# A transformer kernel on eight cores: identity products placed between the second normalisation's waits, and taken from the full attention's beginning

## The chip, the cores and the metric

The kernel runs on all 8 cores of one Trainium2 chip. Each core has a matrix engine (TensorE, PE in the profile; its weight loads are listed as PEld), a vector engine (DVE), a scalar engine (ACT), a general engine (POOL) and a sync engine (SP) that issues transfers. TensorE's clock has two levels here, 1.2 and 2.4 GHz; the profile lists the granted clock as a share of the upper one (0.50 and 1.00). The metric is the device time in microseconds of the slowest core; lower is better.

## The reference

Two transformer layers on x, 4 sequences of 1024 rows of 128 channels:

```
x = L0_attn_x
xn = _layernorm(x, axis=-1)
x = x + _L0_attn_ref(xn, ...) + _L0_ffn_ref(xn, ...)     # causal attention, 16 heads of 64
xn = _layernorm(x, axis=-1)
x = x + _L1_attn_ref(xn, ...) + _L1_ffn_ref(xn, ...)     # full attention, 16 heads of 8; 6 local layers
...
qkv = x @ w_qkv.T                                        # L1_attn
q, k, v = jnp.split(qkv, 3, axis=-1)
q = q * cos + rotate_half(q) * sin
k = k * cos + rotate_half(k) * sin
attn = jax.nn.softmax(jnp.einsum('bhqd,bhkd->bhqk', q, k) / math.sqrt(hd), axis=-1)
```

The local layers are six rounds of windowed attention and a gated feed-forward layer.

## The kernel before

Two cores share a sequence and nothing passes between cores. A core goes through stages, each a block of five instruction streams (one for each engine) that ends with all engines waiting for each other: load, first normalisation, causal attention, second normalisation (`norm1_phase`), full attention (`full_attention_phase`), local layers, output. Inside a stage the streams run on their own and are tied by semaphores. The order of TensorE's pieces in the full attention is a list written out by hand.

**Second normalisation.** Eight tiles of 128 rows are handled in two groups of four (g = 0 and 1, NT = 4). DVE first moves the rows into the order that this core wants: one multiplication of all rows (L738, semaphore `kept`), then two additions (L695, semaphore `turned`, 1 and 2). After the first addition it takes the statistics of group 0 (L700, L703, semaphore `var_done`), after the second those of group 1. POOL turns variances into reciprocal roots (L758, L760, semaphore `rstd_done`), DVE normalises (L708, `xn_done`), TensorE transposes the four tiles of a group (`flip`, L777), ACT copies them out of PSUM (L798, `xT_done`). TensorE then projects: queries and keys of all eight tiles (L786, 256 columns each; the float32 product of a tile is two matmul records), then the values (L790, 128 columns each). When queries and keys of a group are there, DVE rotates the first heads (L721 to L723) and splits them into three bfloat16 parts (L727 to L735), first group 0, then group 1. DVE's L735 of group 1 is its last instruction of the stage. ACT copies the other heads (L804) and the values (L807). POOL clears the staging tiles of the next stage meanwhile (L763 to L769).

**Full attention.** POOL and DVE copy the first heads' parts into a staging tile (L977, six copies each). TensorE transposes them (L1136): piece R1 (5 tiles, row operand) and piece C (8 tiles, column operand), which share a PSUM bank, so that C also waits for ACT's copy of R1 (L1213). When C is copied too, the pieces F0 to F19 of the first pair of heads follow (L1089, 512 columns of scores each), and DVE reduces each to a row maximum (L1168). DVE's L1172 closes a pair, and POOL's L1047 takes its result at once. `steps` runs through the hand-written order.

`keep_busy` is a helper that issues products of the identity with itself, 256 bfloat16 columns each, into a PSUM bank that nobody reads before it is written anew. Before the change, its only use in the code shown here is ahead of the full attention's pieces: 16 products (L1140; the matmul itself is L47).

Of the kernel before, what the change touches and what calls it, by code (L numbers as in the profile page):

```python
# [41 lines left out]
def keep_busy(pe, keep, bank, count):  # L42


    ones = keep.identb[:].rearrange("p (a c) -> p a c", a=1)
    for k in range(count):
        pe.matmul(bank[:, 0:2 * P], keep.identb[:], ones.broadcast_to([P, 2, P]), start=True, stop=True)  # L47
# [93 lines left out]
NT = 4  # L141
# [505 lines left out]
def norm1_phase(nc, keep):  # L647
# [3 lines left out]
    with ExitStack() as ctx:  # L651
# [13 lines left out]
        ps = m.ps("n1_ps", [P, 8, 512])  # L665
        T_BANK, Q_BANK, V_BANK = 0, 2, 6
        loaded = m.sem("n1_loaded")
        kept, turned = m.sem("n1_kept"), m.sem("n1_turned")
        stats_done, var_done, var_eps, rstd_done = (m.sem("n1_" + x) for x in ("stats_done", "var_done", "var_eps", "rstd_done"))
# [4 lines left out]
        def qk_of(g):  # L674

            return ps[:, Q_BANK + 2 * g:Q_BANK + 2 * g + 2, :].rearrange("p b (t h d) -> p (b t) h d", t=2, d=L1_HD)
# [5 lines left out]
        with nc.Block() as block:  # L682

            @block.sync
            def _(sp):
                sp.dma_start(wqkv[:], keep.dram["l1_w"]).then_inc(loaded, 16)
                sp.dma_start(keep.cos1[:], keep.dram["l1_cos"]).then_inc(loaded, 16)
                sp.dma_start(keep.sin1[:], keep.dram["l1_sin"]).then_inc(loaded, 16)
                sp.wait_ge(loaded, 48)
# [81 lines left out]
            @block.tensor  # L771
            def _(pe):

                def flip(g):
                    pe.wait_ge(xn_done, g * NT + NT)
                    for j in range(NT):
                        last = pe.transpose(ps[:, T_BANK + g, j * P:(j + 1) * P], xn[:, g, j, :], keep.ident[:])  # L777
                    last.then_inc(transposed, 1)

                flip(0)  # L780
                flip(1)
                pe.wait_ge(loaded, 48)
                for g in range(GROUPS_):
                    pe.wait_ge(xT_done, g + 1)
                    for j in range(NT):
                        last = pe.matmul(qk_of(g)[:, j].rearrange("p h d -> p (h d)"), xT[:, g, j * P:(j + 1) * P], wqkv[:, 0:2 * DIM], start=True, stop=True)  # L786
                    last.then_inc(mm_done, 1)
                for g in range(GROUPS_):
                    for j in range(NT):
                        last = pe.matmul(ps[:, V_BANK + g, j * P:(j + 1) * P], xT[:, g, j * P:(j + 1) * P], wqkv[:, 2 * DIM:], start=True, stop=True)  # L790
                    last.then_inc(vm_done, 1)
# [123 lines left out]
def full_attention_phase(nc, keep):  # L915
# [12 lines left out]
    with ExitStack() as ctx:  # L928
# [12 lines left out]
        ps = m.ps("fa_ps", [P, 8, 512])  # L941
        S_BANK, Z_BANK = 0, 7
        sem = lambda name: m.sem("fa_" + name)
# [11 lines left out]
        def steps(eng, do, order):  # L955

            for piece, n in fa_sequence(order):
                do(n, n % 4, piece)
# [20 lines left out]
        with nc.Block() as block:  # L979
# [84 lines left out]
            def _(pe):  # L1064
# [72 lines left out]
                                                stage[:, s, side, t].rearrange("p k c -> p (k c)"), keep.identb[:])  # L1137
                        last.then_inc(operand_mm[piece], 1)

                keep_busy(pe, keep, ps[:, S_BANK], 16)  # L1140
                steps(pe, do, (FA_TENSOR_HEAD, FA_TENSOR, FA_TENSOR_TAIL))
                pe.wait_ge(w_loaded, 16)

# [850 lines left out]
```

## Time and profile before

| what | value |
|---|---|
| time, median of 3 runs | 1049.9 us (1049.04 to 1052.45) |
| the profiled execution's own time | 1051.32 us |
| its span, slowest core (core 4) | 1049.5 us |
| spans of the 8 cores | 1041.3 to 1049.5 us |
| PE busy, DVE busy, ACT busy, POOL busy (core 4) | 91%, 78%, 68%, 41% |
| mean granted clock of core 4 | 0.963 |

The span runs from the first to the last instruction of a core; the rest of the own time lies around it. Each core has a clock that is granted to it alone and a count of microseconds from its own start, so that a stage begins at another time on another core. The busy share of PE is modelled from the start of pipelined products and can be read as busy when products only follow each other closely.

### The profile page before, as it was taken

Reading aid. Unit: us, or ns where it says so; the run is one execution under the profiler, and the core shown is the slowest. Engines: PE = TensorE matmul, PEld = TensorE weight load, DVE = VectorE, ACT = ScalarE, POOL = GpSimd, SP = SyncE. Lnnn points to the kernel's source line nnn. Section 1 sums busy time; section 2 is a strip of 40 time slices with the busy share of each in tenths; the row PEclk is TensorE's granted clock in tenths of the full one; section 3 lists DMA queues with packets and bytes.
Section 4 is the critical chain, followed back from the end, with each engine's and each line's share of the span. In section 5 each row is a group of like instructions: output and inputs, shape, how many; then the busy total and the mean of one; then the engine's idle time right before and its main releaser. Section 6 shows DMA issues by size and latency. Waiting matters only on the chain. (4 is left out here: it accounts for less than half of the span.)

```text
span 1049.5 us, 33769 instructions; the slowest of 8 cores (1041.3 to 1049.5 us)
## 1 busy us (share of the span) xinstructions
PE 953.8 (91%) x13315; PEld 625.9 (60%) x13315; DVE 819.6 (78%) x1606; ACT 714.7 (68%) x1390; POOL 435.0 (41%) x647
## 2 busy tenths in 40 slices
PE   1799999999985799998899999999999998999984
PEld 0456665666654234333467676777777676766773
DVE  4577787778775788880898989999999898989842
ACT  1576777677761278885567777777778686777763
POOL 2000000000002544303896767677777676666610
PEclk9899999999998599998899999999999999999996
DMA  4000000000000212200232334343433343413110
GB/s 111 1 1 1 2 1 2 1 2 1 2 1 11 68 56 74 73 4 1 52 97 62 98 87 109 86 120 88 109 85 105 85 107 85 107 49 84 45 46 14
DMA packets 47495, 55.86 MB, mean 53 GB/s; under 512 B 12654, under 2 KB 26732, under 8 KB 47340
## 3 DMA queue, kind: packets, MB, share of 16 engines
q1 hardware_dynamic: 47340, 53.71, 19.5%
q8 instruction: 107, 1.75, 0.7%
q14 instruction: 48, 0.39, 0.1%
HBM read 20.91 MB, written 0.33 MB: 20 GB/s over the span
## 5 line engine op out<-in xcount | busy, mean ns | idle before, releaser
L1552 POOL TENSOR_TENSOR lo_rot<-lo_by_cos,lo_by_sin 128x512 f32<-128x512 f32 x120 | 152.2, 1278 | 88.9 <-DVE lo_by_sin L1768 88.9
L758 POOL TENSOR_SCALAR n_var<-n_meanvar 128x4 f32<-128x4 f32 x2 | 0.8, 382 | 305.7 <-DVE n_meanvar L703 305.7
L1658 PE MATMUL lo_ps<-lo_wqk,lo_xT 128*128 128x512 f32 x240 | 119.5, 617 | 3.2 <-ACT lo_xT L1840 1.6
L1168 DVE TENSOR_REDUCE fa_row_max<-fa_ps 128x1 f32<-128x512 f32 x160 | 101.8, 685 | 23.9 <-PE fa_ps L1089 23.0
L613 ACT ACTIVATE ca_prob<-ca_ps,ca_neg_max 128x256 f32<-128x256 f32 (+7 forms) x128 | 93.9, 740 | 35.0 <-DVE ca_neg_max L556 35.0
L1575 POOL TENSOR_TENSOR lo_unit<-lo_rot,lo_rnorm 128x1024 f32<-128x1024 f32 x60 | 112.9, 1903 | 2.2 <-POOL lo_rnorm L1567 0.2
L1844 ACT ACTIVATE lo_square<-lo_ps 128x512 f32<-128x512 f32 x120 | 72.5, 606 | 43.2 <-PE lo_ps L1658 43.1
L1766 DVE TENSOR_TENSOR lo_by_cos<-lo_ps,lo_tables 128x512 f32<-128x512 f32 x120 | 81.7, 681 | 20.0 <-ACT lo_square L1844 20.0
L1203 ACT ACTIVATE fa_prob<-fa_ps 128x640 f32<-128x640 f32 x128 | 82.8, 704 | 14.3 <-PE fa_ps L1099 9.8
L516 PE MATMUL ca_ps<-ident,ca_prob 128*128 128x128 f32 x576 | 85.1, 282 | 5.7 <-issue 2.7
L516 PEld LDWEIGHTS ca_ps<-ident,ca_prob 128*128 128x128 f32 x576 | 63.2, 142 | 44.7 <-issue 31.6
L556 DVE TENSOR_REDUCE ca_neg_max<-ca_ps 128x2 f32<-128x256 f32 (+3 forms) x64 | 86.9, 1358 | 2.2
L505 PE MATMUL ca_ps<-ca_colT,ca_rowT 64*128 64x512 f32 (+3 forms) x384 | 78.3, 520 | 6.2 <-ACT ca_prob L613 6.1
L1668 PEld LDWEIGHTS lo_ps<-ident,lo_unit 128*128 128x128 f32 x480 | 57.1, 144 | 33.4 <-issue 25.9
L1772 DVE TENSOR_REDUCE lo_sumsq<-lo_square 128x8 f32<-128x512 f32 x120 | 73.5, 670 | 0.0
L528 PE MATMUL ca_ps<-ca_probT,ca_val 128*64 128x256 f32 (+1 forms) x640 | 69.3, 363 | 0.9 <-DVE ca_probT L563 0.9
L1668 PE MATMUL lo_ps<-ident,lo_unit 128*128 128x128 f32 x480 | 64.0, 278 | 3.2 <-POOL lo_unit L1575 3.1
L1875 ACT COPY lo_vrows<-lo_ps 128x512 f32<-128x512 f32 x60 | 34.8, 587 | 45.3 <-PE lo_ps L1663 43.5
L1658 PEld LDWEIGHTS lo_ps<-lo_wqk,lo_xT 128*128 128x128 f32 x240 | 41.7, 194 | 38.2 <-issue 32.4
L563 DVE COPY ca_probT<-ca_ps 128x512 f32<-128x512 f32 x80 | 50.6, 632 | 14.5 <-PE ca_ps L516 14.5
L1663 PE MATMUL lo_ps<-lo_wv,lo_xT 128*128 128x512 f32 x120 | 60.2, 600 | 0.0
L1089 PE MATMUL fa_ps<-fa_colT,fa_rows 64*128 64x512 bf16 x160 | 56.3, 429 | 3.5 <-ACT fa_colT L1213 1.8
(184 smaller groups left out, 2188.0 us busy)
## 6 DMA issues: line engine op xcount, KB each, us to landing
lo_vblocks<-lo_vrows SPq DMA_DIRECT2D x180, 128.0 KB
lo_vblocks<-lo_vrows SPq DMA_DIRECT2D x120, 64.0 KB
lo_wqk<-in_Wqk SPq DMA_DIRECT2D x48, 128.0 KB, 3.0
lo_wv<-in_Wv SPq DMA_DIRECT2D x24, 128.0 KB, 2.9
lo_wo<-in_Wo SPq DMA_DIRECT2D x24, 128.0 KB, 2.6
lo_w<-in_W SPq DMA_DIRECT2D x12, 170.5 KB
l_wqkv<-in_l_w SPq DMA_DIRECT2D x3, 512.0 KB, 10.0
ff_shifted<-y_mid SPq DMA_DIRECT2D x30, 31.8 KB
```

The source lines that it names most:

```text
L505: last = pe.matmul(sc[:, h, k:e], rowT[par][r, t * P:(t + 1) * P], colT[par][r, k:e], start=True, stop=True)
L516: last = pe.transpose(ps[:, T_BANK + g % 2, k * P:(k + 1) * P], prob[:, (TILES * n + t) % 3, h, j * P:(j + 1) * P], keep.ident[:])
L556: dve.tensor_reduce(neg_max[:, t, :], sc[:, :, 0:(t + 1) * P], AX.X, ALU.max, negate=True).then_inc(max_done, 1)
L613: last = act.activation(prob[:, (TILES * n + t) % 3, h, 0:(t + 1) * P], sc[:, h, 0:(t + 1) * P], ACT.Exp, bias=neg_max[:, t, h:h + 1], acc ...
L1168: dve.tensor_reduce(row_max[:, s, t, k, half:half + 1], shared(piece, n), AX.X, ALU.max).then_inc(reduced, 1)
L1203: act.activation(prob[:, j % 2, :, half * HALF_Q:(half + 1) * HALF_Q], ps[:, S_BANK + 2 * (u % 2):S_BANK + 2 * (u % 2) + 2, 0:HALF_Q], ACT ...
L1552: pool.tensor_tensor(rot[:, g].rearrange("p h d -> p (h d)"), by_cos[:, g], by_sin[:, g], ALU.add).then_inc(rot_done[g], 1)
L1575: pool.tensor_tensor(unit[:, a:b].rearrange("p c h d -> p (c h) d"), rot[:, a:b].rearrange("p c h d -> p (c h) d"), rnorm[:, s, 8 * a:8 * ...
L1658: pe.matmul(bank, tokens, wqk[ls][:, col:col + 512], start=True, stop=True).then_inc(qk_mm[c], 1)
L1668: last = pe.transpose(bank[:, j * P:(j + 1) * P], c[:, j * P:(j + 1) * P], keep.ident[:])
L1766: dve.tensor_tensor(oc, src, table(0, 0, LOC_HD), ALU.mult).then_inc(rot_parts[g], 1)
L1772: dve.tensor_reduce(sumsq[:, s, 8 * g:8 * g + 8], square[:, g].rearrange("p (h d) -> p h d", d=LOC_HD), AX.X, ALU.add).then_inc(sumsq_done ...
```

## The change

Sixteen identity products ahead of the full attention's first piece go. In the second normalisation, ahead of the first transposition, TensorE now waits for five signals of DVE and POOL that it didn't wait for before, and issues 6, 8, 5, 8 and 7 identity products (34 in all) behind them, into the bank that the values' projection uses later.

```diff
@@ -777,6 +777,9 @@
                         last = pe.transpose(ps[:, T_BANK + g, j * P:(j + 1) * P], xn[:, g, j, :], keep.ident[:])
                     last.then_inc(transposed, 1)
 
+                for sem, value, count in ((kept, 1, 6), (turned, 1, 8), (var_done, NT, 5), (turned, 2, 8), (rstd_done, 1, 7)):
+                    pe.wait_ge(sem, value)
+                    keep_busy(pe, keep, ps[:, V_BANK, :], count)
                 flip(0)
                 flip(1)
                 pe.wait_ge(loaded, 48)
@@ -1137,7 +1140,6 @@
                                                 stage[:, s, side, t].rearrange("p k c -> p (k c)"), keep.identb[:])
                         last.then_inc(operand_mm[piece], 1)
 
-                keep_busy(pe, keep, ps[:, S_BANK], 16)
                 steps(pe, do, (FA_TENSOR_HEAD, FA_TENSOR, FA_TENSOR_TAIL))
                 pe.wait_ge(w_loaded, 16)
```

The helper that both places call:

```
def keep_busy(pe, keep, bank, count):
    ones = keep.identb[:].rearrange("p (a c) -> p a c", a=1)
    for k in range(count):
        pe.matmul(bank[:, 0:2 * P], keep.identb[:], ones.broadcast_to([P, 2, P]), start=True, stop=True)
```

## Rows read from the trace of the kernel before

**Rows 1.** Spans and mean granted clock of two cores.

```profile
core 0: 1048.1 us, clock 0.967
core 4: 1049.5 us, clock 0.963
```

**Rows 2.** Timeline of core 4, 325 to 335: start, length, engine, line, operation.

```profile
324.39 0.75 DVE L738 TENSOR_SCALAR xq<-xres,turn 128x1024 f32<-128x1024 f32 x1 [1.27 <-PEq L632]
...
325.18 0.88 DVE L695 SCALAR_TENSOR_TENSOR xq<-xres,turn,xq 128x640 f32<-128x640 f32 x1
...
330.30 1.12 PE L777 MATMUL n_ps<-ident,n_xn 128*128 128x128 f32 x4 [7.91 <-DVE n_xn L708]
...
331.88 1.12 PE L777 MATMUL n_ps<-ident,n_xn 128*128 128x128 f32 x4 [0.46 <-DVE n_xn L708]
...
332.79 2.77 PE L786 MATMUL n_ps<-n_wqkv,n_xT 128*128 128x256 f32 x6
```

**Rows 3.** Timeline of core 4, 335 to 345.

```profile
335.34 0.99 POOL L765 MEMSET fa_val<- 128x512 f32 x2
...
336.53 0.42 DVE L721 TENSOR_TENSOR n_by_cos<-n_ps,l_cos 128x256 f32<-128x256 f32 x1 [4.70 <-PE n_ps L786]
...
338.14 1.95 PE L790 MATMUL n_ps<-n_wqkv,n_xT 128*128 128x128 f32 x16
...
341.72 0.42 DVE L735 TENSOR_TENSOR qk<-n_rest,qk 128x256 bf16<-128x256 f32 x1
...
342.45 1.24 POOL L977 COPY fa_stage<-qk 128x80 bf16<-128x80 bf16 x6 [5.77 <-POOLq L682]
...
342.47 2.67 PE L47 MATMUL fa_ps<-identb 128*128 128x256 bf16 x16 [2.38 <-PEq L682]
```

**Rows 4.** Timeline of core 4, 345 to 352.

```profile
344.93 0.74 PE L1136 MATMUL fa_ps<-identb,fa_stage 128*128 128x128 bf16 x5
...
349.37 3.08 DVE L1168 TENSOR_REDUCE fa_row_max<-fa_ps 128x1 f32<-128x512 f32 x5 [5.56 <-PE fa_ps L1089]
```

**Rows 5.** Stretches of core 4: engines' busy time, granted clock, DMA share, GB/s.

```profile
322.00:324.00 2.00, 0.39 (x4) 0.20 (x2) 0.69 (x1) 0.00 (x0) 0.00 (x0) 1.00 0.00 0
...
326.00:328.00 2.00, 0.00 (x0) 0.00 (x0) 1.90 (x11) 0.00 (x0) 0.50 (x1) 0.59 0.25 70
...
336.00:338.00 2.00, 2.00 (x9) 1.67 (x9) 1.41 (x5) 0.62 (x1) 0.62 (x5) 0.85 0.00 0
...
342.00:344.00 2.00, 1.53 (x12) 1.34 (x13) 1.49 (x7) 0.00 (x0) 1.55 (x9) 0.86 0.16 37
...
370.00:372.00 2.00, 2.00 (x19) 0.52 (x15) 1.29 (x2) 1.51 (x3) 0.00 (x0) 0.81 0.30 55
```

**Rows 6.** TensorE's instructions of L786, core 4: durations in ns, first and last start.

```profile
L786 PE MATMUL n_ps<-n_wqkv,n_xT x16: 379/610/635, 332.8 to 337.9; 128*128 128x256 f32 x16
```

**Rows 7.** Timeline of core 0, 340 to 351.

```profile
343.58 1.91 PE L47 MATMUL fa_ps<-identb 128*128 128x256 bf16 x16 [2.16 <-PEq L682]
...
345.32 0.44 PE L1136 MATMUL fa_ps<-identb,fa_stage 128*128 128x128 bf16 x5
...
349.06 2.48 DVE L1168 TENSOR_REDUCE fa_row_max<-fa_ps 128x1 f32<-128x512 f32 x4 [4.16 <-PE fa_ps L1089]
```

**Rows 8.** Stretches of core 0, as in rows 5.

```profile
344.00:346.00 2.00, 1.76 (x19) 1.44 (x17) 0.90 (x5) 0.20 (x1) 2.00 (x13) 1.00 0.09 25
...
372.00:374.00 2.00, 2.00 (x22) 0.78 (x18) 1.42 (x3) 1.60 (x3) 0.00 (x0) 0.92 0.29 61
```

**Rows 9.** Core 2: timeline of the products, and a stretch behind them.

```profile
342.51 3.01 PE L47 MATMUL fa_ps<-identb 128*128 128x256 bf16 x16 [2.54 <-PEq L682]
...
346.00:348.00 2.00, 0.66 (x9) 0.46 (x8) 0.00 (x0) 1.12 (x2) 2.00 (x5) 0.86 0.98 206
```

**Rows 10.** POOL's take-over of the second pair's maxima: core 0, then core 4.

```profile
379.02 0.23 POOL L1047 CAST fa_stage<-fa_max_of 128x10 bf16<-128x10 f32 x1 [11.55 <-DVE fa_max_of L1172]
...
378.57 0.23 POOL L1047 CAST fa_stage<-fa_max_of 128x10 bf16<-128x10 f32 x1 [10.77 <-DVE fa_max_of L1172]
```

## Prediction, made before the change was run

> **What bounds the kernel now.** I read the spans of the cores first [rows 1]: core 4 is the slowest (1049.5 us), core 0 ends 1.4 us earlier. Nothing passes between cores, so the time follows the slowest one, and a gain counts only as far as the next core has it too. Then I read the timeline of the stage that is changed and of the beginning of the next one [rows 2 to 4], and beside it the granted clock in short stretches [rows 5]. The reader is to see three things.
>
> First, TensorE stands still while DVE reorders, takes statistics and normalises. Its last products of the causal attention end at about 322.4 (0.39 us of work in 322 to 324), the next one starts at 330.30, when DVE has the first group normalised [rows 2, 5]. In that hole the clock falls: 0.59 over 326 to 328 means that it was high for 0.36 us, so it fell at 326.4.
>
> Second, the projection then runs mostly at the low level, and DVE waits 4.70 us for its first half [rows 3]. The clock comes back at 336.6 (0.85 over 336 to 338). With 16 records, the first starting at 332.79 and the last at 337.9, of which 3.8 us low and 1.3 us high [rows 6], the distance is 0.427 us low and 0.214 us high: 3.81/0.427 + 1.3/0.214 = 15.
>
> Third, the stage's end is DVE's: from its first rotation (336.53) to the end of its last instruction (341.72 + 0.42 = 342.14) it works without a hole worth naming, and the next stage starts 0.3 us later [rows 3]. So the chain is: DVE's normalisation of group 1, flip(1), half of the projection, DVE's rotation and splitting, barrier, staging copies, R1, C, first F, DVE's row maxima, one after the other.
>
> **The change, part by part.**
>
> *The waits and the 34 products.* All five signals come before flip(0) could start anyhow: the last of them is the first group's root, on which DVE's normalisation waits too. Behind the added waits only flip(0) and what follows it are queued on TensorE. A product takes 0.109 us at the high level (core 0: 16 in 1.91, the last one some 0.27 long [rows 7]) and about 0.22 at the low one (core 2: 3.01 for 16, of which the first 0.6 us are like core 0's [rows 9]). The first six start at about 325.2 behind L738 and end at 325.9; the next eight start at 326.1, after the first L695 [rows 2].
>
> I don't expect these few to hold the clock at 326.4. The row that is nearest: at the beginning of the full attention, core 4's clock fell at 343.4 (0.86 over 342 to 344), when the 16 products had been running for a microsecond behind a pause of 2.38 us [rows 3, 5]. Core 0's products, behind a like pause of 2.16 us, ran at the high level to their end and beyond [rows 7, 8], so it can go either way. Here 0.9 us of products would have run by 326.4, behind a pause of 2.8, less than core 4's. So I take the fall as it is. About 9 of the 34 are done by then; the other 25 go at 0.22 at first, back to back, and that lifts the clock: core 2's 16 products and five transposes lifted it at 346.5 (0.86 over 346 to 348), 4.0 us after they began [rows 9]; the projection lifted it 3.8 us after it began [rows 2, 5]. From 326.1 that gives about 330.0. By then 3.6 us at 0.22 have made 16 more; the last 9 go at 0.11 in 1.0 us. So flip(0) starts at 331.0 in place of 330.30. That costs nothing as long as flip(1) decides: it waits for DVE's second group until 331.88 whatever TensorE does [rows 2], and the four transposes of flip(0) fit into the 0.9 us before it. Without that cover each microsecond more would be one of the path.
>
> *The projection at the high level.* From flip(1) to the projection it is 0.91 us now (332.79 - 331.88); at half the spacing of its four transposes I take 0.65, so the projection starts at 332.5. Eight records at 0.214 for 0.427 make 7 x 0.213 = 1.5 less, the last one's own length 0.25 less (379 for 635 ns [rows 6]). Sum 2.0 us: DVE starts at 334.5 for 336.53. The second half ends at 332.5 + 15 x 0.214 + 0.5 = 336.2, and DVE asks for it only at 334.5 + 2.8 = 337.3 (half of its 5.6 us), so DVE's chain is whole and moves by 2.0. The values' 16 records, 1.95 us [rows 3], end at 338.1 and ACT's copies follow DVE as before. Nearest bound below: POOL's clears end at 336.3 or so and now lie beside DVE's first splitting; two of them are 0.5 us each [rows 3]. If one holds a DVE instruction up, 0.5 is lost. The Trainium skill, SBUF, "Who interferes with whom", says that a DVE copy or cast in a two-port mode and a POOL instruction shut each other out for a whole instruction; by it the sum would be 1.5 instead of 2.0. I take 2.0, as only the last half microsecond clear can meet a cast. The next stage begins at 340.4.
>
> *The 16 products go.* R1 needs only POOL's six copies, 1.24 us after the start of the stage. On core 4 R1 starts 2.46 us after the products' start (344.93 - 342.47), because the products take that long [rows 3, 4]; without them 1.3. That is 1.16 us. On core 2 it is more, 1.5 (its products took 3.01), on core 0 less, 0.44 (345.32 - 343.58 = 1.74) [rows 7, 9]. From R1 to DVE's first row maximum it is 4.44 us on core 4 (349.37 - 344.93) at the low level, and 3.74 on core 0, which had R1 and C at the high one: 0.7 us are at stake. TensorE now ends the values at 338.1 and has nothing until 341.7, so the low level is the likelier one for R1 and C, as core 4 has it now. I book 1.16 for core 4, and for core 0 0.44 less up to 0.7 for the lost level.
>
> The Trainium skill, TensorE: Matmul & The Clock Gate, "Why this matters for your kernels", warns of pauses between bursts of products, after which the engine is back at the half level; it speaks against taking the 16 away. By it core 0 loses the 0.7; the trace has core 0's high level only behind the 16 products [rows 8].
>
> *Further on.* During the first pair DVE's row maxima set the pace (five in 3.08 us) and the level doesn't matter. It does at the clock's rise, 370.8 on core 4 (0.81 over 370 to 372), 21.4 us behind DVE's first maximum; on core 0 372.3 (0.92 over 372 to 374), 23.2 us behind [rows 4, 5, 7, 8]. The second pair's maxima are taken over 29.20 us after the first maximum on core 4 and 29.96 on core 0 [rows 10]: 1.8 us of a later rise cost 0.76. All of core 4's work comes 3.2 us earlier. I take it that the rise, which the denser work of the second pair brings, moves along to within some tenths; core 0's shows that it can lag by two.
>
> **Sum.** Core 4: 2.0 + 1.16 = 3.2. Core 0: 2.0 + 0.44 - 0.3 (part of the level) + up to 0.7 (its late rise may come right) = 2.1 to 2.8, and it had 1.4 in hand. So core 4 stays the slowest: span 1046.3, own time 1051.32 - 3.2 = 1048.1. The profiled execution is 1.4 us above the median of the runs; the same 3.2 from 1049.9 gives **1046.7 us**. What changes by 0.3% (3.15 us) or less can't be told from no change in this kernel.
>
> **Rivals.**
> 1. *The clock's rise in the full attention doesn't move along.* It stays at 370.8 on core 4, now 24.6 us behind the first maximum, 3.2 later: 3.2 x 0.76/1.8 = 1.3 given back; 1048.0. For it: core 0's rise was late already. Chance 0.2.
> 2. *The first pieces of the full attention get the high level too.* If the values' products hold it across the pause, core 4 has core 0's 3.74 us: 0.7 more, 1046.0. For it: core 0; against: a pause of 3.6 us. Chance 0.15.
> 3. *The products don't do what they are for:* the clock comes back only when it did, and the projection stays low. Then only the 1.16 is left, 1048.7. For it: products of an identity are mostly zeros. Against: core 2, where they lifted the clock. Chance 0.1.
> 4. *Slower.* The 34 run at 0.22 and the level is low until the stage's end. The last 25 end at 326.4 + 25 x 0.22 = 331.9, flip(0) and flip(1) follow with 1.0 us each, the projection starts near 334.1 and ends at 341.1 (15 x 0.427 + 0.635), the values at 344.6 (16 x 0.22), ACT's last copy at 345.2: the next stage starts at 345.5 for 342.45, 3.0 later, less 1.16: 1.9, and the time is 1049.9 + 1.9 = 1051.8. It decides from the point where the values end after some 342.7, over 4 us later than forecast. Against it: rows 5 and 9, where under 4 us of dense work lifted the clock. Chance 0.04.
>
> **How the numbers follow.** Forecast 0.51, rivals 0.2, 0.15, 0.1 and 0.04. The forecast's own range is 1045.9 to 1047.5, from the 0.5 of the clears and from core 0. The border of faster by over 0.3%, 1046.75, cuts it in half: 0.26 of it plus rival 2 and a remainder, 0.43; slower by over 0.3% (1053.05) is reached only by rival 4 with something added, 0.03; the rest, 0.54, is within 0.3%. The range of 8 in 10 reaches from 1045.2 (rival 2, with some of the runs' spread of 1049.04 to 1052.45) to 1048.9 (rival 3).
>
> **What would show it.** Right: granted clock 1.00 from before 331 through the projection; L786 mostly at about 0.38 us; DVE's L721 10.1 us behind L738 (now 12.1); the next stage's copies 16.0 behind L738 (now 18.1); R1 1.3 us behind them; first maximum 5.7 behind them (now 6.9). Wrong: the clock is at 0.50 at 333; flip(1) waits for TensorE and not for DVE; a rise more than 23 us behind the first maximum; or another core than 4 that has the last word with less gain.

## The result, and the profile after

The changed kernel takes 1046.55 us (median of 20 runs) against 1049.8 us (20 runs of the kernel before, timed beside it). The ratio is 0.9971, with a 95% interval of 0.9960 to 0.9982: a gain of 0.29%, 3.0 us, small but clear of no change (3.25 us in the medians). The forecast was 3.2 us and 1046.7 us. In some executions, whatever the kernel, pairs of cores are granted a lower clock and take longer (two of the 20 here, 1128.07 and 1165.68 us, and most executions of the experiments, those behind their own three ratios too), so this ratio leaves such executions out, and mean spans and late markers below are those of the "used cores", with a mean granted clock of 0.957 or more. The profiled execution itself took 1046.43 us for 1051.32, 4.9 us less; why that is more than 3.2 stands further down.

Spans of two cores of the changed kernel; core 1 is the slowest of the eight now:

```profile
core 1: 1044.6 us, clock 0.966
...
core 4: 1042.9 us, clock 0.969
```

The timeline of core 4 from 324 to 348, the rows that answer to [rows 2 to 4] (lines move by 3 behind the first edit and by 2 behind the second):

```profile
324.22 0.76 DVE L738 TENSOR_SCALAR xq<-xres,turn 128x1024 f32<-128x1024 f32 x1 [1.27 <-PEq L632]
...
325.03 5.82 PE L47 MATMUL n_ps<-identb 128*128 128x256 bf16 x34 [2.81 <-DVE xq L738]
...
330.69 0.60 PE L777 MATMUL n_ps<-ident,n_xn 128*128 128x128 f32 x4
...
331.71 0.66 PE L777 MATMUL n_ps<-ident,n_xn 128*128 128x128 f32 x4 [0.42 <-DVE n_xn L708]
...
332.20 3.62 PE L789 MATMUL n_ps<-n_wqkv,n_xT 128*128 128x256 f32 x16
...
334.21 0.42 DVE L721 TENSOR_TENSOR n_by_cos<-n_ps,l_cos 128x256 f32<-128x256 f32 x1 [2.56 <-PE n_ps L789]
...
336.33 0.46 DVE L733 CAST qk<-n_rest 128x256 bf16<-128x256 f32 x1
...
339.59 0.43 DVE L735 TENSOR_TENSOR qk<-n_rest,qk 128x256 bf16<-128x256 f32 x1
340.32 1.24 POOL L980 COPY fa_stage<-qk 128x80 bf16<-128x80 bf16 x6 [3.67 <-POOLq L682]
...
341.61 0.71 PE L1139 MATMUL fa_ps<-identb,fa_stage 128*128 128x128 bf16 x5 [4.00 <-POOL fa_stage L980]
...
346.02 2.48 DVE L1170 TENSOR_REDUCE fa_row_max<-fa_ps 128x1 f32<-128x512 f32 x4 [4.35 <-PE fa_ps L1092]
```

Count everything from DVE's L738, which stands at the beginning of the stage. The projection takes 3.62 us for its 16 records and starts 7.98 us behind L738 (8.40 before). The first rotation comes at 9.99 (12.14). The staging copies come at 16.1 (18.1), R1 1.27 behind them (2.46), the first row maximum at 21.80 (24.98). That is 3.18 us of gain up to the full attention's first maximum.

The granted clock of core 4 in the stretches that answer to [rows 5]:

```profile
326.00:328.00 2.00, 2.00 (x11) 1.43 (x12) 1.93 (x11) 0.00 (x0) 0.61 (x2) 0.56 0.18 40
328.00:330.00 2.00, 2.00 (x13) 1.49 (x11) 1.97 (x12) 0.00 (x0) 1.71 (x3) 0.58 0.00 0
338.00:340.00 2.00, 0.00 (x0) 0.00 (x0) 1.85 (x5) 1.78 (x3) 0.00 (x0) 0.98 0.00 0
366.00:368.00 2.00, 2.00 (x18) 0.45 (x14) 0.66 (x3) 1.36 (x3) 0.00 (x0) 0.70 0.01 3
```

The helper is called `keep_busy`, but on this core the products don't keep the clock up. It falls at 326.3 (0.56 over 326 to 328), as it did before at 326.4, while the products run; the products go on at the low level and bring it back at 329.7 (0.58 over 328 to 330), where it used to come back at 336.6. It falls again at 339.9, in the pause behind the values, so R1 and C run low. In the full attention it returns at 367.2, 21.2 us behind the first maximum (21.4 before).

POOL takes the second pair's maxima, core 4, beside [rows 10]:

```profile
375.23 0.23 POOL L1050 CAST fa_stage<-fa_max_of 128x10 bf16<-128x10 f32 x1 [10.77 <-DVE fa_max_of L1174]
```

That is 29.21 us behind the first maximum, before 29.20: the gain is still whole there, 51.0 us behind L738 for 54.2.

One core has less of it. On core 0 (timeline from 318 to 338) a cast of DVE's splitting lies beside POOL's clear of the value tiles:

```profile
320.36 0.75 DVE L738 TENSOR_SCALAR xq<-xres,turn 128x1024 f32<-128x1024 f32 x1 [1.28 <-PEq L632]
...
331.30 0.98 POOL L765 MEMSET fa_val<- 128x512 f32 x2
331.66 0.77 DVE L729 CAST qk<-n_rot 128x256 bf16<-128x256 f32 x1
...
334.90 0.29 DVE L729 CAST qk<-n_rot 128x256 bf16<-128x256 f32 x1
...
336.74 1.23 POOL L980 COPY fa_stage<-qk 128x80 bf16<-128x80 bf16 x6 [4.11 <-POOLq L682]
```

The same instruction takes 0.77 us beside the clear and 0.29 us without it, and the copies come 16.4 us behind L738 in place of 16.1. On core 4 it goes the other way round: the first cast takes 0.31 us and the clear beside it 1.13 us for both tiles in place of 0.98, and then the second cast (L733), beside POOL's small fills (L768, L769), takes 0.46.

### The profile page after: what moved, and what is told of

Same layout as the page of the kernel before. It is cut to its first block and busy times, and to the rows that moved or that the text cites. A ratio compares the mean times of both kernels' runs of the same rounds, so it can differ in the third digit from the quotient of the medians.

```text
span 1044.6 us, 33805 instructions; the slowest of 8 cores (1038.7 to 1044.6 us)
## 1 busy us (share of the span) xinstructions
PE 953.4 (91%) x13333; PEld 624.8 (60%) x13333; DVE 820.0 (78%) x1606; ACT 715.7 (69%) x1390; POOL 434.3 (42%) x647
```

## The experiments

The other kernels were run to read distances within a core. Their times decide nothing: the three ratios on record (34 products only 1.0189, doubled 1.0117, tuned for the second time 1.0151) have intervals 2.3 to 3.2% wide, for effects of 0.3% or less. All distances are microseconds. The staging copies are DVE's here, which start 0.02 us behind POOL's. "Second pair" is POOL's L1047 (L1050) of the second pair.

| kernel | first rotation behind L738 | staging copies behind L738 | R1 behind copies | first maximum behind copies | first maximum behind L738 | second pair behind first maximum | second pair behind L738 |
|---|---|---|---|---|---|---|---|
| before (core 4) | 12.14 | 18.08 | 2.46 | 6.90 | 24.98 | 29.20 | 54.2 |
| changed (core 4) | 9.99 | 16.12 | 1.27 | 5.68 | 21.80 | 29.21 | 51.0 |
| 34 products only (cores 1, 5) | 9.99 | 16.11 | 3.2 to 3.3 | 6.86 | 22.97 | 30.07 | 53.0 |
| removal only (core 6) | 12.12 | 18.06 | 1.27 | 5.68 | 23.74 | 29.71 | 53.5 |
| last three lots (core 4) | 9.99 | 16.12 | 1.27 | 5.68 | 21.80 | 29.22 | 51.0 |
| last three lots (core 6) | 11.20 | 17.14 | 1.27 | 5.42 | 22.56 | 30.12 | 52.7 |
| doubled (core 0) | 11.69 | 17.63 | 1.27 | 5.42 | 23.05 | 30.08 | 53.1 |
| doubled (core 1) | 13.35 | 19.29 | 1.27 | 5.68 | 24.97 | 29.22 | 54.2 |
| clears later (core 0) | 9.99 | 15.95 | 1.27 | 5.68 | 21.63 | 29.21 | 50.8 |
| held, 22 + 8 products (core 7) | 9.98 | 16.11 | 1.26 | 4.79 | 20.90 | 29.46 | 50.4 |
| held and clears later (core 6) | 9.98 | 16.08 | 1.26 | 4.80 | 20.88 | 29.48 | 50.4 |
| tuned, 16 + 8 and clears later (core 3) | 9.98 | 15.94 | 1.27 | 4.80 | 20.74 | 29.63 | 50.4 |

What is left further on shows in a marker of the local layers, ACT's first copy of `zT` (L1879; L1881 in the changed kernel), and in the mean spans. The standard error of a mean span is 0.4 to 1.0 us.

| kernel | L1879 behind L738, used cores of the profile | mean span (used cores of all runs), beside it the kernel before |
|---|---|---|
| before | 212.6 to 213.8 on seven cores, 210.8 on core 0 | |
| changed, first profile and its 20 runs | 209.4 to 209.9 on 8 | 1040.2 (152) |
| changed, again | 209.6 to 210.0 on 4 | 1041.0 (32), before 1044.3 (44) |
| changed, third | 209.7 to 210.7 on 8 | 1040.7 (28), before 1043.0 (50) |
| 34 products only | 211.4 to 214.2 on 6 | 1043.8 (32), before 1043.8 (56) |
| removal only | 211.1, 211.4 on 2 | 1045.1 (30), before 1043.8 (56) |
| last three lots | 209.6 to 209.9 on 4, 211.6 and 211.8 on 2 | 1043.0 (24), before 1043.8 (56) |
| doubled | 212.5 to 216.0 on 4 | 1045.3 (26), before 1043.8 (56) |
| clears later | 209.5 to 209.7 on 6 | 1040.2 (26), before 1042.8 (62) |
| clears later, again | 209.4, 209.5 on 2 | 1041.4 (32), before 1044.3 (44) |
| held | 212.5, 212.7 on 2 | 1042.8 (36), before 1042.8 (62) |
| held and clears later | 212.1 to 214.3 on 6 | 1042.3 (40), before 1042.8 (62) |
| tuned | 211.7 to 212.8 on 6 | 1043.5 (38), before 1044.3 (44) |
| tuned, again | 211.5 to 212.5 on 4 | 1042.3 (20), before 1043.0 (50) |

**One part alone: the 34 products, the 16 stay.**

```diff
+                keep_busy(pe, keep, ps[:, S_BANK], 16)
                 steps(pe, do, (FA_TENSOR_HEAD, FA_TENSOR, FA_TENSOR_TAIL))
```

> The 34 products are there, the 16 at the full attention's beginning stay. My theory (two separate gains, each on DVE's chain): the copies of the full attention begin 16.1 us behind L738 as in the changed kernel (18.1 before), the clock is at 1.00 from about 5.4 us behind L738; R1 begins 1.7 us behind the copies if the level holds through the 16 products, 2.2 to 2.8 if it falls during them; the first row maximum 5.5 to 6.9 us behind the copies. Time 1.7 to 2.0 us below the kernel before, ratio 0.9981 to 0.9984. Rival (the gain is mostly that of the removed products, the projection's is given back at the barrier): copies still begin 18 us behind L738 and the ratio is 1.000. A second rival: the 16 products now find the clock high and cost nothing more than their 1.9 us, so that almost the whole 3.1 us is there: ratio 0.997.

Core 0, timeline from 328 to 346, then POOL's take-over of the second pair, then two stretches:

```profile
337.27 3.41 PE L47 MATMUL fa_ps<-identb 128*128 128x256 bf16 x16 [2.96 <-PEq L682]
...
340.51 0.44 PE L1139 MATMUL fa_ps<-identb,fa_stage 128*128 128x128 bf16 x5
...
344.12 2.48 DVE L1171 TENSOR_REDUCE fa_row_max<-fa_ps 128x1 f32<-128x512 f32 x4 [5.53 <-PE fa_ps L1092]
```

```profile
374.19 0.23 POOL L1050 CAST fa_stage<-fa_max_of 128x10 bf16<-128x10 f32 x1 [11.66 <-DVE fa_max_of L1175]
```

```profile
366.00:368.00 2.00, 2.00 (x17) 0.46 (x10) 0.99 (x3) 1.10 (x2) 0.00 (x0) 0.58 0.22 59
```

The stage's gain is there (copies at 16.4 on core 0, at 16.1 on the cores of the table), and it gets through the barrier. Where the expectation failed is the 16: the pause before them is 2.96 us now and the clock falls before they begin, so they take 3.41 us and push R1 to 3.2 us behind the copies (2.46 before). The first maximum gains 2.0 us over the kernel before. Of these, 0.86 are lost again by the second pair (30.07 in place of 29.21): the clock's rise comes at 367.7 (0.58 over 366 to 368), 23.6 us behind the first maximum. So 1.1 is left at that place; in the mean spans nothing of it can be seen (1043.8 for both). It is my first rival of the prediction, in a kernel where it does happen.

**The other part alone: the 16 go, no product is added.**

```diff
-                keep_busy(pe, keep, ps[:, S_BANK], 16)
                 steps(pe, do, (FA_TENSOR_HEAD, FA_TENSOR, FA_TENSOR_TAIL))
```

> The 16 products go, the 34 are not added. My theory: the second normalisation is as before (copies 18.1 us behind L738), R1 starts 1.27 us behind the copies and the first row maximum 5.4 to 5.7 behind them, in place of 6.6 to 6.9: 1.1 us on most cores, ratio 0.9988 to 0.9991. Together with the kernel that has the 34 alone the two make the 3.1 us of the change. Rival (the 16 hold the level that R1 and C need): the first maximum comes no earlier than 6.5 us behind the copies and the ratio is 1.000 or above.

The first maximum gains 1.2 us (23.74 behind L738), with R1 and C low, 5.68 behind the copies on most cores. Half a microsecond of it goes again by the second pair, whose maxima are taken 29.5 to 29.85 us behind the first maximum, and the mean span shows no gain (1045.1 beside 1043.8, a difference within 1.3 standard errors). At the first maximum the parts add up to the change (2.0 + 1.2 for 3.2). At the second pair they don't: 1.1 + 0.7 against 3.2. What makes the difference is the rise of the clock. Counted from L738 it comes at 46.0 to 46.8 us in the kernel before and with either part alone, and at 42.6 to 43.3 in the changed kernel's first profile: it stays near its old time when the work moves by 1 or 2 us and moves along when the work moves by 3.2.

**Fewer products: only the last three lots.**

```diff
-                for sem, value, count in ((kept, 1, 6), (turned, 1, 8), (var_done, NT, 5), (turned, 2, 8), (rstd_done, 1, 7)):
+                for sem, value, count in ((var_done, NT, 5), (turned, 2, 8), (rstd_done, 1, 7)):
```

> Only the lots behind the statistics of group 0, the second addition and the root stay (5, 8 and 7 products), the first two (6 and 8) go. In the changed kernel the first two didn't keep the clock up: it fell about 2 us behind L738 all the same. If they are of no use, this kernel does what the changed one does: DVE's first rotation 10.0 us behind L738, ratio 0.997. My theory: they are needed for the clock's return, which wants dense work from early on. Without them the return is later, beyond the start of the projection at 8 us behind L738, on most cores near 8.8 us: the projection's first records run at 0.43 us, its first rotation comes 10.3 to 10.8 us behind L738, 0.3 to 0.8 us of the 2.0 are lost, ratio 0.9973 to 0.9980. At worst the return is where it was before (12.2 us behind) and all 2 us are lost, ratio 0.999.

It splits the cores. Three of them do all that the changed kernel does. On the other five the 20 products run at 0.22 us to their end, both transpositions follow behind them, and 1.2 us is lost at the first rotation. Core 4 first, then core 6:

```profile
319.75 0.76 DVE L738 TENSOR_SCALAR xq<-xres,turn 128x1024 f32<-128x1024 f32 x1 [1.27 <-PEq L632]
...
322.81 3.63 PE L47 MATMUL n_ps<-identb 128*128 128x256 bf16 x20 [5.06 <-DVE n_meanvar L703]
...
329.74 0.42 DVE L721 TENSOR_TENSOR n_by_cos<-n_ps,l_cos 128x256 f32<-128x256 f32 x1 [2.56 <-PE n_ps L789]
```

```profile
324.82 0.75 DVE L738 TENSOR_SCALAR xq<-xres,turn 128x1024 f32<-128x1024 f32 x1 [1.27 <-PEq L632]
...
327.87 4.45 PE L47 MATMUL n_ps<-identb 128*128 128x256 bf16 x20 [5.05 <-DVE n_meanvar L703]
...
332.11 1.91 PE L777 MATMUL n_ps<-ident,n_xn 128*128 128x128 f32 x8
...
336.02 0.43 DVE L721 TENSOR_TENSOR n_by_cos<-n_ps,l_cos 128x256 f32<-128x256 f32 x1 [3.78 <-PE n_ps L789]
```

```profile
332.00:334.00 2.00, 2.00 (x11) 1.72 (x9) 0.24 (x1) 0.79 (x2) 1.70 (x1) 0.53 0.00 0
```

On core 6 the clock is back at 333.9 (0.53 over 332 to 334), 9.1 us behind L738, in the changed kernel it is 5.5. The loss is larger than the 0.3 to 0.8 that I had expected, because I had only counted the projection's slow records and not that the products, at half the pace, hold up both transpositions. The first two lots don't hold the clock on most cores; they bring its return forward in time for flip(0), on every core of the three profiles of the changed kernel.

**More products: each lot doubled.**

```diff
+                for sem, value, count in ((kept, 1, 12), (turned, 1, 16), (var_done, NT, 10), (turned, 2, 16), (rstd_done, 1, 14)):
```

> Each of the five lots doubled: 68 products. Theory: with 12 by the first addition and 16 behind it TensorE is busy without a hole from 0.8 us behind L738, the clock may stay up on some cores, but even at the high level 68 products take 7.4 us and end 8.2 us behind L738, at the low level in part 9 to 10. Both transpositions then wait for the products and not for DVE: flip(0) starts at 8.2 to 10 us behind L738, the projection 1.6 us later at 9.5 to 11.5 (8.0 in the changed kernel), the first rotation at 11.5 to 13.5. Time 1.5 to 3.5 us above the changed kernel, ratio to the kernel before 0.9985 to 1.0005. Rival (a held clock is worth more than the wait): no later than the changed kernel, 0.997.

Core 0, whose clock now stays high through the stage, and core 1, where it falls for a time:

```profile
324.03 7.60 PE L47 MATMUL n_ps<-identb 128*128 128x256 bf16 x68 [2.81 <-DVE xq L738]
331.47 1.04 PE L777 MATMUL n_ps<-ident,n_xn 128*128 128x128 f32 x8
334.91 0.42 DVE L721 TENSOR_TENSOR n_by_cos<-n_ps,l_cos 128x256 f32<-128x256 f32 x1 [4.26 <-PE n_ps L789]
```

```profile
321.57 9.26 PE L47 MATMUL n_ps<-identb 128*128 128x256 bf16 x68 [2.81 <-DVE xq L738]
330.67 1.04 PE L777 MATMUL n_ps<-ident,n_xn 128*128 128x128 f32 x8
334.11 0.43 DVE L721 TENSOR_TENSOR n_by_cos<-n_ps,l_cos 128x256 f32<-128x256 f32 x1 [5.93 <-PE n_ps L789]
```

Products ahead of a piece are free only as long as that piece waits for something else. Here eight transposes wait for the products, and the first rotation comes 1.7 us (core 0) or 3.4 us (core 1) later than in the changed kernel. A clock that doesn't fall in this stage (core 0) is worth less than the queue that it takes. This is the bound of the forecast's cover: with 34 the products ended 0.6 us behind the old start of flip(0) and 1.0 us ahead of flip(1).

**The casts beside the clears.**

```diff
                 pool.memset(keep.stage[:], 0.0).then_inc(keep.stage_cleared, 1)
+                pool.wait_ge(lo_done, 1)
                 for s in range(2):
                     pool.memset(keep.val[s][:], 0.0).then_inc(keep.stage_cleared, 1)
```

> The changed kernel, with POOL waiting for DVE's splitting of group 0 to end before it clears the two value tiles. In the changed kernel a cast of DVE (L729 or L733) that lay beside POOL's clear L765 took 0.46 to 0.77 us in place of 0.29. My theory (the clears hold the casts up): all casts of L729 and L733 take 0.29 to 0.31, DVE's chain from the first rotation to the last splitting takes 5.61 us as before (5.81 and 6.10 now), and the copies of the full attention begin 15.95 us behind L738 (16.1 to 16.4 now). Gain 0.15 to 0.45 us over the changed kernel, ratio to the kernel before 0.9966 to 0.9970. Rival (casts are late because of ACT's read of the same bank, or of TensorE's writes): the cast stays at 0.46 or more and nothing moves. Danger: the clears now end 13 to 14 us behind L738; were they later than 15.8, they would hold the stage's end.

> The changed kernel with POOL's two value clears behind DVE's splitting of group 0. Its first maximum came 21.65 us behind L738 where the changed kernel had 21.8, and 22.08 on a core where a cast lay beside a clear. The slowest core sets the time: 0.15 to 0.4 us below the changed kernel, too little to tell by time, ratio to the kernel before 0.9966 to 0.9969.

Core 0 of the first of the two runs:

```profile
331.68 0.30 DVE L729 CAST qk<-n_rot 128x256 bf16<-128x256 f32 x1
332.47 0.29 DVE L733 CAST qk<-n_rest 128x256 bf16<-128x256 f32 x1
...
333.28 0.99 POOL L766 MEMSET fa_val<- 128x512 f32 x2 [1.90 <-DVE qk L735]
```

The clear L766 (L765) takes 0.99 us for both tiles, which is its length in the kernel before, and both casts of group 0 are back at 0.29 to 0.30. The copies come 15.94 to 15.98 us behind L738 on all 16 cores of the two runs; in the two more runs of the changed kernel (below) they come at 16.1 on nine cores and at 16.4 on seven. So the clears cost 0.15 us on one kind of core and 0.45 on the other. A gain of this size can't be told by time or span.

**The level through R1, C and the first F.**

```diff
                     last.then_inc(vm_done, 1)
+                keep_busy(pe, keep, ps[:, T_BANK, :], 22)
...
+                keep_busy(pe, keep, ps[:, S_BANK], 8)
                 steps(pe, do, (FA_TENSOR_HEAD, FA_TENSOR, FA_TENSOR_TAIL))
```

> The changed kernel with 22 more identity products behind the values' projection and 8 ahead of the full attention's first piece. They fill the pause of 4.0 us in which TensorE has nothing. My theory: the clock stays at 1.00 through R1, C and the first F; the 22 end before DVE's last instruction of the stage and the 8 (0.9 us) before POOL's copies (1.27), so they cost nothing; the first row maximum comes 4.8 to 5.1 us behind the copies in place of 5.68. Gain 0.6 to 0.9 us over the changed kernel, ratio to the kernel before 0.9962 to 0.9966. Rival (the level between here and the first maxima does not matter): 5.68 as now, 0.997. Rival on the other side: the clock falls behind R1 nevertheless, and the 8 run at 0.22 and push R1 to 1.8 us behind the copies: 0.9975.

> Both edits at once: POOL's later clears and the 30 products around the stage's end. If the two gains are separate parts of one chain, the sum holds: copies 15.95 us behind L738, first maximum 4.8 to 5.1 behind them, 20.8 to 21.0 behind L738 in place of 21.8. Gain about 0.9 us over the changed kernel, ratio to the kernel before 0.9958 to 0.9963. Rival: the clock's rise in the second pair of heads doesn't come earlier with the work, so that the maxima of the second pair come 30 us and not 29.2 behind the first maximum, and all is given back.

Both do it: first maximum 4.80 us behind the copies for 5.68, 0.88 less. The eight products are done before the copies are, so R1 still begins at 1.27. The 22 end a little behind DVE: copies at 16.08 even with later clears. And a part is given back: the second pair comes 29.25 to 29.7 us behind the first maximum (29.2 in the changed kernel). More is lost later, as the next kernel shows.

**Tuned: later clears, 16 products behind the values, 8 ahead of R1.**

> Later clears, 16 identity products behind the values' projection in place of 22, and 8 ahead of the full attention's first piece. With 22 the copies began 16.08 us behind L738 with later clears, 0.13 later than without these products, so the 22 ended a little behind DVE. With 16: copies 15.95 us behind L738, R1 1.27 and first maximum 4.80 us behind the copies (5.68 in the changed kernel), 20.75 behind L738. The second pair's maxima come 29.2 to 29.6 us behind the first, since the clock's rise comes at 20.5 to 21 us behind the first maximum or later: 50.0 to 50.4 behind L738 for 51.0 in the changed kernel. Gain 0.6 to 1.0 us over the changed kernel, ratio to the kernel before 0.9960 to 0.9964. Rival: the rise comes later in proportion and nothing is left at the second pair, 0.9970.

> The kernel with later clears and products around the stage's end once more. First maximum 20.75 us behind L738, second pair's maxima 50.35 behind it for 51.0 in the changed kernel: 0.65 us below the changed kernel, ratio to the kernel before 0.9964. A core whose clock is low when the stage begins, as one was in the run before, loses 0.5 of this.

Core 3 of the first of the two runs: timeline from 317 to 342, then POOL's take-over, then a stretch.

```profile
331.42 1.91 PE L47 MATMUL n_ps<-identb 128*128 128x256 bf16 x16
...
334.14 1.32 DVE L982 COPY fa_stage<-qk 128x128 bf16<-128x128 bf16 x6 [0.32 <-PEq L682]
...
335.41 0.45 PE L1141 MATMUL fa_ps<-identb,fa_stage 128*128 128x128 bf16 x5 [0.23 <-POOL fa_stage L982]
...
338.94 3.68 DVE L1173 TENSOR_REDUCE fa_row_max<-fa_ps 128x1 f32<-128x512 f32 x6 [3.48 <-PE fa_ps L1094]
```

```profile
368.57 0.23 POOL L1052 CAST fa_stage<-fa_max_of 128x10 bf16<-128x10 f32 x1 [11.21 <-DVE fa_max_of L1177]
```

```profile
360.00:362.00 2.00, 2.00 (x18) 0.41 (x14) 1.29 (x2) 1.33 (x3) 0.00 (x0) 0.65 0.18 66
```

The first maximum comes 20.74 us behind L738, 1.06 less than in the changed kernel; the clock's rise, at 361.4 (0.65 over 360 to 362), lags 22.5 us behind it, and the second pair's maxima come 29.63 behind it and 50.4 behind L738. That is 0.65 us better than the changed kernel at the second pair and 3.8 better than the kernel before. On one core of the 16 the first rotation came only at 10.51 us, since the clock was low as the stage began; on three others the clock fell 18.7 us behind L738, and the first maximum came at 21.24 to 21.28.

The lead does not last. TensorE of core 3 about 200 us behind L738, the same place on core 4 of the changed kernel, and ACT's first copy of `zT` on both (core 3, then core 4):

```profile
514.28 1.47 PE L1694 MATMUL lo_ps<-lo_kT,lo_qT 64*32 64x64 f32 x128
518.13 1.82 PE L1668 MATMUL lo_ps<-lo_wv,lo_xT 128*128 128x512 f32 x2 [2.39 <-issue]
...
530.43 1.07 ACT L1884 COPY lo_zT<-lo_ps 128x512 f32<-128x512 f32 x2 [0.17 <-PE lo_ps L1721]
```

```profile
521.95 1.61 PE L1691 MATMUL lo_ps<-lo_kT,lo_qT 64*32 64x64 f32 x128
523.49 1.12 PE L1665 MATMUL lo_ps<-lo_wv,lo_xT 128*128 128x512 f32 x2
...
534.09 1.07 ACT L1881 COPY lo_zT<-lo_ps 128x512 f32<-128x512 f32 x2 [0.17 <-PE lo_ps L1718]
```

TensorE stands still for 2.39 us, waiting for nothing that the profile names, and its clock falls at 518.4 (0.61 over 518 to 520), just as it goes on; in the changed kernel the same products follow each other at once. ACT's copy comes 212.2 us behind L738 for 209.9. All 18 used cores of the held, both and tuned kernels have such a hole of 2.0 to 2.7 us, which ends 199.6 to 201.8 us behind L738 (on 15 of them the clock falls within 1.3 us of its end). None of the 28 used cores of the changed kernel and of the later clears has one, and the mean spans of these two kernels are 1.6 to 2.6 us lower beside them. So the version is worse than the changed kernel, as far as mean spans tell, and its gain at the second pair is no gain of the kernel. What TensorE waits for in the hole stays open. In the held kernel, with 30 instead of 24 products more, the hole lies ahead of another instruction (L1693). The doubled kernel has one too (four of four cores), and so have two of the six cores with the 34 products only. That it has to do with the length of TensorE's program is a guess, which no run tests.

**The changed kernel, twice more.**

> The changed kernel itself, beside the next two on the same chip. By the distances within a core (first maximum 21.8 us behind L738 for 24.9 before, the second pair's 51.0 for 54.2) its time is 3.1 us lower, ratio 0.9970. Rival (the profile's 4.9 us is the true size, and the second half of the kernel gains as well): 0.9953.

> The changed kernel once more, for the time beside the next one. Distances within a core: first maximum 21.8 us behind L738 (22.1 where a cast lies beside a clear), the second pair's 51.0. Ratio to the kernel before 0.9970.

In all 12 used cores the first maximum comes 21.8 or 22.1 us behind L738 and the second pair's 51.0 to 51.3. The mean spans are 3.2 and 2.3 us below those of the kernel before beside them, with a standard error of the difference of 0.8 and 0.9. The 3.2 us are not an accident of one execution. No new ratio came of these runs. On one used core of each (core 1, core 3) the clock didn't fall in the stage at all, and flip(0) came at 5.91; the first rotation still came at 9.98.

## Why the prediction was right, and where it was not

**The fall, the return and flip(0).** Forecast: fall at 326.4 all the same, return about 330.0, flip(0) at 331.0. Measured on core 4: 326.3, 329.7 and 330.69 (6.47 us behind L738, for 5.91 before). The delay of flip(0) cost nothing, since flip(1) waited for DVE at 7.49 as before. The doubled lots show what this cover was worth. The fourth rival (low level to the stage's end) needed the opposite: the values ended 13.4 us behind L738, before 15.7.

**The projection.** Forecast: start at 332.5, first rotation at 334.5, 2.0 us sooner. Counted from L738 it was 2.15 us sooner (9.99 for 12.14).

**DVE's chain behind it.** Here a term was mis-sized. I took the chain as whole at 5.61 us and booked 2.0 at the stage's end. It took 5.81 on core 4 and 6.1 on core 0 because of the cast beside the clear, so the stage's end gained 1.96 and 1.67. The bound of 0.5 that I had named held it, but I gave as my reason that only the last half microsecond of clear could meet a cast; it did, for 0.15 on one kind of core and 0.45 on the other. The page on SBUF of the Trainium skill ("Who interferes with whom": a DVE copy or cast in a two-port mode and a POOL instruction shut each other out) would have had 1.5. The trace agrees with its rule, 0.77 for 0.29 us beside the clear, and the moved clears put it back to 0.30. Nearly its full price, 0.45, was met on core 0 alone in the first profile, and on seven of 16 cores in the next two.

**The 16 products.** Forecast 1.16 on core 4: R1 at 1.3 behind the copies (1.27), low level for R1 and C, first maximum 5.7 (5.68). Right on core 4. On core 0 the low level came as said, but the sum booked only 0.3 of its 0.7: the first maximum was 5.70 behind the copies for 5.50, so this part lost 0.2 there, and the stage's end gave 0.33 less than booked. The sum still came out, 2.3 us at the second pair against 2.1 to 2.8, because core 0's late rise came right and gave 0.85 (29.11 for 29.96). These are misses that cancel. The second rival (a high level through R1 and C on core 4) did not come. The Trainium skill's warning about pauses between bursts (TensorE: Matmul & The Clock Gate, "Why this matters for your kernels") was met as well: the level fell in the pause at 339.9, and holding it is worth 0.88 us at the first maximum, as the kernel with 22 and 8 products shows (I had put 0.7 on it), and nothing at the end of the kernel, by the mean spans.

**The rise in the full attention.** Forecast: moves along. It did in the changed kernel, 21.2 us behind the first maximum. But the reason that I gave, that denser work brings it, is not enough. With the products alone the first maximum moved by 2.0 and the rise came 23.6 behind it, with the tuned version it came 22.5 behind it. The rise does not move in proportion to the work, and a shift of 3.2 happens to fit it: that the gain arrived whole was luck in this step. The rival of 0.2 was undervalued as a mechanism: it took part of the gain in the kernels with one part alone and in the tuned one.

**The slowest core and the size.** I had written that a change of 0.3% or less can't be told from none; with 20 runs of each kernel 0.29% could. I forecast that core 4 stays the slowest. It was core 1 in the profiled execution. From the first maximum to its end core 4 took 700.1 us before and 696.9 after, core 1 697.0 before and 699.9 after; the eight cores lie between 693.5 and 700.3 before and between 693.4 and 699.9 after. Such differences come from behind the first maximum, in code that the change doesn't touch, and vary from core to core in each execution. That is why one profile shows 4.9 us, and 20 runs against 20 show 3.0 to 3.25. What makes them was not traced.

**The doubt on identities.** The third rival (products that are mostly zeros don't count) fell: 34 of them brought the clock back 3.4 us after its fall.

## What to carry to other kernels

Count distances within a core from one marker at the head of the stage: 0.15 us could be told from them here, where runs spread by 5 us. But follow them to a marker far behind the change, and beside it look at the mean spans: the tuned kernel led by 0.65 us at 51 us behind L738 and was 2.3 us behind at 210. Filler work on an engine is free only while what is queued behind it waits for another engine, so work out that start first and stay below it, at the slow pace too. And a gain that reaches a later change of the clock may be kept or given back there: undo the parts one by one, as parts that add up at one place (2.0 + 1.2) need not add up 30 us later (1.1 + 0.7).

## What the runs showed of the hardware

- In the changed stage the clock falls about 2.0 us behind L738 on most cores, with six products just done and eight more in flight, and is back 3.4 us later; without the products it came back 12.2 us behind L738 on core 4. On two of 20 used cores of the changed kernel it didn't fall.
- The same 16 products take 1.91 us with the clock high, behind a pause of 2.16 us (core 0 before), and 3.41 us behind a pause of 2.96 us, when the clock had fallen 0.3 us before they began (core 0, 34 products only).
- A DVE cast of 128x256 elements took 0.29 us alone and up to 0.77 us beside a POOL clear, and was back at 0.30 when the clear was moved. Or the cast took 0.31 and the clear was 0.15 us longer.
- In the kernels with 24 or 30 products more around the stage's end, TensorE has a hole of 2.0 to 2.7 us some 180 us after that stage, which the profile puts down to no engine and no transfer.
- In the kernel with only the last three lots, cores of one execution differ by 1.2 us in the same stage, and what differs ahead of it is the moment at which the clock had fallen: 2.29 us or more behind L738 it was back 5.7 behind, up to 2.24 behind L738 it was back 8.5 or later.
